# Layer one's gate network in pixel quarters over strips of the array, its shifted copies made by DMA, and the norms' scale and shift on Pool

### What is the reference?

```python
# C = 256 channels, 32 groups; the gate network has C // 8 = 32 hidden channels
x = group_norm(hidden_states, pre_g, pre_b)
x = x + pos_emb
s1 = silu(conv2d(x, sa_w1, sa_b1, 0))        # 256 -> 32, 1x1
s2 = silu(conv2d(s1, sa_w2, sa_b2, 1))       # 32 -> 32, 3x3
spatial_weights = sigmoid(conv2d(s2, sa_w3, sa_b3, 0))   # 32 -> 1, 1x1
spatial_enhanced = x * spatial_weights
sh = group_norm(x, norm_g, norm_b).reshape(b, c, S).transpose(0, 2, 1)
...
combined = jnp.concatenate([standard_out, multi_out], axis=-1)
fused = silu(combined @ ff_w1.T + ff_b1) @ ff_w2.T + ff_b2
final = fused @ out_w.T + out_b
final = final.transpose(0, 2, 1).reshape(b, c, h, w)
final = group_norm(final, post_g, post_b)
return final + residual
```

### What does the change do?

- c1 is computed once and no longer three times: the image is cut in four quarters of 256 pixels, each in a strip of 32 columns of the array, so that its result lies on 128 partitions (4 quarters x 32 channels) x 256 pixels. c2 is laid out in the same way, c3 takes its four quarters from strips of rows. Tanh and VectorE's steps between them work on 128 x 256 in place of 96 or 32 x 1024.
- VectorE writes the three shifted copies as three tiles of 128 x 256 (`shifted`), and twelve DMAs on the sync queue (32 partitions x 1 KB each) bring them into `s1`, where c2 reads 96 partitions.
- c2 moves from behind step 9 to behind step 11, c3 from 12 to 14; ScalarE's tanh jobs go from 6, 10, 13 to 6, 12, 15.
- In all three norms, Pool computes scale and shift behind its power step (four steps in a row on Pool); VectorE stops at the variance.

```diff
+def group_variance(dve, n, small, gn_step, slots, job, eps):
+    step = gn_steps(dve, n, gn_step)
+    slots.wait_full(dve, n, job)
+    averages = slots.tile(job)[:, 0:2 * CK].rearrange("p (a c) -> p a c", c=CK)
+    step(dve.tensor_copy(small[:, GN_GROUP_MEAN:GN_GROUP_SQUARE + 1], averages), 6)
+    dve.sem_inc(slots.free_sem(job), 1)
+    step(dve.tensor_tensor(small[:, GN_MEAN2], small[:, GN_GROUP_MEAN], small[:, GN_GROUP_MEAN], ALU.mult), 7)
+    step(dve.scalar_tensor_tensor(out=small[:, GN_VAR], in0=small[:, GN_GROUP_SQUARE], scalar=eps, in1=small[:, GN_MEAN2],
+                                  op0=ALU.add, op1=ALU.subtract), 8)
...
-    front_after = {1: "stat_pre", 4: "stat_norm", 5: "c1", 9: "c2", 12: "c3"}
-    front_vec_steps = ["x0_0", "x0_1", "sh0", "sh1", "u1", "s1_0", "s1_1", "s1_2", "u2", "s2"]
+    front_after = {1: "stat_pre", 4: "stat_norm", 5: "c1", 11: "c2", 14: "c3"}
+    gate_after = (6, 12, 15)
+    front_vec_steps = ["x0_0", "x0_1", "sh0", "sh1", "u1", "g1_0", "g1_1", "g1_2", "u2", "s2"]
     vec_steps = (["gate", "msh0", "msh1"] + ["norm_0", "norm_1", "norm_2", "norm_3"]
...
-        wc1 = weights(CK, 3 * F)
+        wc1 = weights(CK, F)
         wc2 = weights(3, F)
-        wc3 = weights(1, P)[0:F, 0]
+        wc3 = weights(1, P)[:, 0]
...
+        shifted = uu[:, QUARTER:].rearrange("p (j y x) -> p j y x", j=3, x=W)
+        s1_flat = x[0:3 * F].rearrange("p a n -> p (a n)")
...
         stored = sig("stored", 16, 16)
-        gn = [(sig(f"gn{i}_step", GN_STEPS), sig(f"gn{i}_rstd", 1)) for i in range(3)]
+        gn = [(sig(f"gn{i}_step", 8), sig(f"gn{i}_scaled", 4, 4)) for i in range(3)]
+        gn_weights = [(pre_g, pre_b), (norm_g, norm_b), (post_g, post_b)]
...
-        padded = sig("padded", 2)
+        padded = sig("padded", 4)
+        spread = sig("spread", 12 * 16)
+        first_quarters = sig("first_quarters", 3)
...
+            def spread_pixels(n):
+                sp.wait_ge(front_vecs.sem, front_vecs.done(n, "g1_2"))
+                for j in range(3):
+                    for q in range(P // F):
+                        at = W + q * QUARTER + 1 - j
+                        sp.dma_start(s1_flat[j * F:(j + 1) * F, at:at + QUARTER],
+                                     uu[q * F:(q + 1) * F, (j + 1) * QUARTER:(j + 2) * QUARTER]).then_inc(spread.sem, 16)
...
+                if follows:
+                    spread_pixels(n + 1)
...
-            def rstd(i, n):
-                step, ready = gn[i]
-                pool.wait_ge(step.sem, step.at(n, 8))
-                pool.tensor_tensor(small[i][:, GN_RSTD], small[i][:, GN_VAR], minus_half[:], ALU.pow).then_inc(ready.sem, 1)
+            def scaling(i, n):
+                moments, scaled = gn[i]
+                gamma, beta = gn_weights[i]
+                def step(instruction, k):
+                    instruction.then_inc(scaled.sem, 1)
+                    pool.wait_ge(scaled.sem, scaled.at(n, k))
+                pool.wait_ge(moments.sem, moments.at(n, 8))
+                step(pool.tensor_tensor(small[i][:, GN_RSTD], small[i][:, GN_VAR], minus_half[:], ALU.pow), 1)
+                step(pool.tensor_tensor(small[i][:, GN_SCALE], small[i][:, GN_RSTD], gamma, ALU.mult), 2)
+                step(pool.tensor_tensor(small[i][:, GN_MOVED], small[i][:, GN_GROUP_MEAN], small[i][:, GN_SCALE], ALU.mult), 3)
+                step(pool.tensor_tensor(small[i][:, GN_SHIFT], beta, small[i][:, GN_MOVED], ALU.subtract), 4)
             def borders(n):
                 pool.wait_ge(front_vecs.sem, front_vecs.done(n, "x0_1"))
                 pool.sem_inc(padded.sem, 1)
                 pool.memset(s1, 0.0).then_inc(padded.sem, 1)
-                pool.wait_ge(padded.sem, padded.at(n, 2))
+                pool.memset(shifted[:, 0, :, W - 1:W], 0.0).then_inc(padded.sem, 1)
+                pool.memset(shifted[:, 2, :, 0:1], 0.0).then_inc(padded.sem, 1)
+                pool.wait_ge(padded.sem, padded.at(n, 4))
...
                         raise_sums(n, g, t)
                 if follows:
-                    rstd(0, n + 1)
+                    scaling(0, n + 1)
...
-                        rstd(1, n + 1)
+                        scaling(1, n + 1)
                 if follows:
                     pool.wait_ge(added[0].sem, added[0].at(n, len(adds[0])))
                     ones_in_stack(n + 1)
-                rstd(2, n)
+                scaling(2, n)
...
             def first_norm(n):
-                act.wait_ge(gn[0][0].sem, gn[0][0].at(n, GN_STEPS))
+                act.wait_ge(gn[0][1].sem, gn[0][1].at(n, 4))
                 for c in range(CK):
                     affine(0, n, x, x0, c, front_acts)
-            def tanh(n, job, rows, bias, sem):
+            def tanh(n, job, rows, cols, bias, sem):
                 slots.wait_full(act, n, job)
-                act.activation(th[0:rows], slots.tile(job)[0:rows], ACT.Tanh, scale=0.5, bias=hvec[0:rows, bias:bias + 1]).then_inc(sem, 1)
+                act.activation(th[0:rows, 0:cols], slots.tile(job)[0:rows, 0:cols], ACT.Tanh, scale=0.5, bias=hvec[0:rows, bias:bias + 1]).then_inc(sem, 1)
             def gate_net(n, layer):
                 if layer == 1:
-                    tanh(n, "c1", 3 * F, 0, front_acts.sem)
+                    tanh(n, "c1", P, QUARTER, 0, front_acts.sem)
                 elif layer == 2:
-                    act.wait_ge(front_vecs.sem, front_vecs.done(n, "s1_2"))
-                    tanh(n, "c2", F, 1, front_acts.sem)
+                    act.wait_ge(front_vecs.sem, front_vecs.done(n, "g1_2"))
+                    tanh(n, "c2", P, QUARTER, 1, front_acts.sem)
                 else:
                     act.wait_ge(front_vecs.sem, front_vecs.done(n, "s2"))
-                    tanh(n, "c3", P, 2, slots.free_sem("c3"))
+                    tanh(n, "c3", P, N, 2, slots.free_sem("c3"))
...
                             first_norm(n + 1)
-                        if i in (6, 10, 13):
-                            gate_net(n + 1, (6, 10, 13).index(i) + 1)
+                        if i in gate_after:
+                            gate_net(n + 1, gate_after.index(i) + 1)
...
-                    linear(n, job, [wc1[:, c] for c in range(CK)], [x0[:, c] for c in range(CK)], rows=3 * F)
+                    slots.wait_free(pe, n, job)
+                    for c in range(CK):
+                        for q in range(P // F):
+                            mm = pe.matmul(slots.tile(job)[q * F:(q + 1) * F, 0:QUARTER], wc1[:, c], x0[:, c, q * QUARTER:(q + 1) * QUARTER],
+                                           start=c == 0, stop=c == CK - 1, tile_position=(0, q * F))
+                    mm.then_inc(slots.full_sem(job), 1)
                 elif job == "c2":
-                    pe.wait_ge(front_vecs.sem, front_vecs.done(n, "s1_2"))
-                    linear(n, job, [wc2[0:3 * F, dy] for dy in range(3)],
-                           [s1[:, dy:dy + H].rearrange("p y x -> p (y x)") for dy in range(3)], rows=F)
+                    pe.wait_ge(spread.sem, spread.at(n, 12 * 16))
+                    slots.wait_free(pe, n, job)
+                    for dy in range(3):
+                        for q in range(P // F):
+                            own = s1[:, dy + q * QUARTER // W:dy + (q + 1) * QUARTER // W].rearrange("p y x -> p (y x)")
+                            mm = pe.matmul(slots.tile(job)[q * F:(q + 1) * F, 0:QUARTER], wc2[0:3 * F, dy], own,
+                                           start=dy == 0, stop=dy == 2, tile_position=(0, q * F))
+                    mm.then_inc(slots.full_sem(job), 1)
                 elif job == "c3":
                     pe.wait_ge(front_vecs.sem, front_vecs.done(n, "s2"))
-                    linear(n, job, [wc3], [uu[0:F]])
+                    slots.wait_free(pe, n, job)
+                    for q in (0, 2, 1, 3):
+                        own = slice(q * F, (q + 1) * F)
+                        if q == 1:
+                            pe.wait_ge(first_quarters.sem, first_quarters.at(n, 2))
+                        mm = pe.matmul(slots.tile(job)[:, q * QUARTER:(q + 1) * QUARTER], wc3[own], uu[own, 0:QUARTER],
+                                       start=True, stop=True, tile_position=(q * F, 0))
+                        mm.then_inc(slots.full_sem(job) if q == 3 else first_quarters.sem, 1)
                 elif job[0] == "v":
...
-                group_norm(dve, n, x, stats, small[0], gn[0][0], slots, "stat_pre", gn[0][1], EPS, pre_g, pre_b)
+                group_moments(dve, n, x, stats, small[0], gn[0][0])
+                group_variance(dve, n, small[0], gn[0][0], slots, "stat_pre", EPS)
                 for c in range(CK):
                     dve.wait_ge(front_acts.sem, front_acts.done(n, f"aff{c}"))
                     front_step(dve.tensor_tensor(x0[:, c], x0[:, c], pos[:, c], ALU.add))
                 dve.wait_ge(front_vecs.sem, front_vecs.done(n, "x0_1"))
```

(47 more changed lines are left out.)

### What did one profiled run look like?

One profiled execution on the slowest core, in us unless ns is written; L12 is line 12 of the kernel. 1 busy time (PEld: TensorE's weight loads), 2 busy tenths in 40 slices (PEclk: granted clock), 3 DMA queues, 4 the chain that ended last, 5 costly groups with the idle time before them and its releaser, 6 DMA issues. The chain is left out here.

```text
span 3965.3 us, 40164 instructions
## 1 busy us (share of the span) xinstructions
PE 3430.2 (87%) x13616; PEld 2025.6 (51%) x13616; DVE 2445.4 (62%) x2174; ACT 1410.5 (36%) x1487; POOL 1471.6 (37%) x701
## 2 busy tenths in 40 slices
PE   5899899899899889899899996999999699387876
PEld 2444444444444444444444453777777588265654
DVE  2756756756756666656656653777777533466766
ACT  1352452452442442442442442222222122244443
POOL 1453452452452452452452461233332200133334
PEclk8999999999999999999999997999999799598988
DMA  2431432432432432432422421000000200201000
GB/s 83 100 98 52 109 91 55 105 91 57 104 91 61 106 84 63 107 82 69 102 81 74 96 70 44 22 32 21 21 21 32 100 1 1 111 22 43 21 32 32
DMA packets 66203, 256.42 MB, mean 65 GB/s; under 512 B 10848, under 2 KB 11872, under 8 KB 58592
## 3 DMA queue, kind: packets, MB, share of 16 engines
q1 hardware_dynamic: 50016, 170.15, 13.7%
q0 software_dynamic: 16000, 83.89, 10.2%
HBM read 48.21 MB, written 33.55 MB: 21 GB/s over the span
## 5 line engine op out<-in xcount | busy, mean ns | idle before, releaser
L1074 DVE TENSOR_REDUCE l_mcol<-l_slot 128x1 f32<-128x1024 f32 x640 | 770.3, 1222 | 456.0 <-PE l_slot L773 450.6
L773 PE MATMUL l_slot<-l_stack 96*128 96x512 f32 (+2 forms) x2304 | 757.8, 452 | 91.0 <-ACT l_probs L633 51.5
L633 ACT ACTIVATE l_probs<-l_slot 128x1024 f32<-128x1024 f32 x640 | 630.5, 1022 | 572.7 <-PE l_slot L773 296.9
L528 POOL TENSOR_TENSOR l_sums<-l_sums,l_probs 128x1024 f32<-128x1024 f32 x256 | 656.0, 2563 | 184.3 <-ACT l_probs L633 175.4
L773 PEld LDWEIGHTS l_slot<-l_stack 96*128 96x128 f32 (+2 forms) x2304 | 411.3, 197 | 515.7 <-ACT l_probs L633 195.4
L911 PE MATMUL l_out<-l_probs,l_v 128*128 128x512 f32 x512 | 251.4, 617 | 29.1 <-ACT l_probs L633 29.1
L868 PE MATMUL l_out<-l_probs,l_v 128*32 128x512 f32 x2048 | 275.5, 613 | 0.0
L902 PE MATMUL l_slot<-l_stack 128*128 128x512 f32 x768 | 260.3, 447 | 0.0
L528 POOL TENSOR_TENSOR l_sums<-l_probs 128x1024 f32<-128x1024 f32 x48 | 114.1, 2377 | 242.6 <-ACT l_probs L633 213.3
L547 POOL TENSOR_TENSOR l_qm_km<-l_qm_km,l_combined 128x1024 fp32r<-128x1024 f32 x32 | 75.3, 2353 | 343.6 <-ACT l_combined L680 343.6
L2194 POOL TENSOR_TENSOR l_sum<-l_sum,l_probs 128x1024 f32<-128x1024 f32 x48 | 120.3, 2507 | 211.6 <-ACT l_probs_hi L2253 211.6
(11 more groups left out here) (275 smaller groups left out, 6169.3 us busy)
## 6 DMA issues: line engine op xcount, KB each, us to landing
l_stack<-l_probs SPq DMA_DIRECT2D x384, 128.0 KB, 2.7
l_sums<-l_probs POOLq DMA_DIRECT2D x48, 1024.0 KB, 7.1
l_x<-x SPq DMA_DIRECT2D x32, 1024.0 KB, 4.9
l_sums<-l_probs POOLq DMA_DIRECT2D x48, 512.0 KB, 4.6
l_stack<-l_combined SPq DMA_DIRECT2D x16, 1024.0 KB, 6.2
l_stack<-l_qm_km SPq DMA_DIRECT2D x16, 1024.0 KB, 4.6
l_sums<-l_probs SPq DMA_DIRECT2D x8, 1024.0 KB, 5.1
l_combined<-x SPq DMA_DIRECT2D x8, 1024.0 KB, 6.1
```

The lines of the kernel that those rows point to most:

```text
L528: pool.tensor_tensor(dst, dst if t > 1 else pr[:, tile_at[hd, 0] % RING], pr[:, tile_at[hd, t] % RING], ALU.add)\
L633: act.activation(pr[:, e % RING], slots.tile(f"s_{hd}_{t}")[:], ACT.Exp, scale=scale).then_inc(exped.sem, 1)
L773: mm = pe.matmul(out, l, r[:, h * HALF:(h + 1) * HALF], start=i == 0, stop=i == len(left) - 1)
L1074: dve.tensor_reduce(mcol[:, i, t:t + 1], slots.tile(job)[:], AX.X, ALU.max).then_inc(slots.free_sem(job), 1)
```

### What were the times without the change?

| | before |
|---|---|
| median of 3 runs | 3974.86 us (3970.86 to 3977.18) |
| profiled execution: its own time / span in the trace | 3966.97 / 3965.3 us |
| granted TensorE clock, mean | 0.943 of full |
| TensorE busy | 3430.2 us (87%) |
| VectorE busy | 2445.4 us (62%) |
| Pool busy | 1471.6 us (37%) |
| ScalarE busy | 1410.5 us (36%) |
| copies of 128 KB on the sync queue, issue to landing | 2.7 us median |

### What did the forecast say?

TensorE was taken as the bound: 5.5 us from strips, 2.2 of stall and perhaps 1 of slow products, together 8.7 us per image, times seven 61 us. Expected 3914 us, 3888 to 3950 in 8 of 10 cases.

### Faster or slower?

New time over old: 0.970, so faster.

| | before | after |
|---|---|---|
| median of runs | 3974.86 us (3970.86 to 3977.18) | 3855.63 us (3851.45 to 3857.41) |
| ratio to before, 95% interval | | 0.970 (0.968 to 0.972) |
| profiled execution: its own time / span | 3966.97 / 3965.3 us | 3857.41 / 3855.7 us |
| granted TensorE clock, mean | 0.943 | 0.953 |
| TensorE busy | 3430.2 us | 3342.4 us (87%) |

The kernel became 3.0% faster, 119 us by the medians and 110 us between the two profiled executions. A fourth run of before took 6686.32 us and counts neither in its median (with it, 3976.02 us) nor in the ratio.

The account below looks back on a forecast made before the run.

Parts of the forecast that it names:

- That TensorE is the bound where the gate network is woven in: Second sixteen-step stretch of each of the first seven images: TensorE hardly idles outside one stall, and other engines wait for it.
- What the quarter strips save: First and second convolution on TensorE, 3.6 and 5.3 us per image: 4.6 to 6.7 us go, say 5.5.
- column time: First and second convolution: with four strips side by side a quarter of the column time is left, 0.9 and 1.3 us.
- weight loads of 109 ns set the pace: First and second convolution: 16 and 24 instructions, each with a 32-column load, make 1.7 and 2.6 us.
- The third product, taken as nothing: Third convolution of the gate network on TensorE: its saving was counted as nothing.
- The stall behind the first norm: TensorE idles 4.15 us per image; with four Pool steps of 0.84 us, 2.2 us go, perhaps 1 us of slow products.
- Nothing at the loop return: Return of the image loop: the prediction had no term for it.
- That the transfers are hidden: Twelve transfers before the second convolution: 7.9 us to issue, 11 us with landing; it starts 15 us behind its input.
- That the reciprocals come in time: VectorE's reciprocals behind the second convolution end about 4 us before TensorE needs them, so little is given back.
- That gain and transfers cancel ahead of the loop: Ahead of the image loop: gain and added transfers about cancel.

### Why was the prediction wrong: two terms too small and one missing?

The kernel went from 3974.9 to 3855.6 us. The direction was right; the forecast of 3914 us, with 3888 as its lower bound, had 61 us where 119 came. The main cause is TensorE's own time per image: it fell in three places, and the forecast had two of them, both too small: 50 us from the gate network's products, 31 us at the first norm, and 21 us, not forecast, at the return of the image loop.

- **That TensorE is the bound where the gate network is woven in: right.** When the old column time was put back on TensorE alone, with VectorE's and ScalarE's work light, 6.1 of the 6.3 us added per image reached the fusing products, 43 of the 50.6 us that the kernel took more.
- **What the quarter strips save, forecast as 5.5 us per image: 6.9 us.** The three products went from 10.9 to 4.1 us. The step that failed was the middle between "column time" and "weight loads of 109 ns set the pace": c1's 16 loads would be 1.7 us end to end and the second convolution's 24 would be 2.6, but the two took 1.07 and 1.50 us, close to the 0.9 and 1.3 us of their columns. The Trainium skill ("TensorEngine Tiling (Array Packing)", section "Key Properties") says that tiles can load weights and multiply in parallel; by that rule the column time counts, and the trace agrees. The third product, taken as nothing, gave 0.5 us. Over seven images, with 0.3 us of a wait that vanished, it is 50 us.
- **The stall behind the first norm, forecast as 3.2 us per image: 3.5 to 5.1 us.** Pool's small steps were priced at 0.84 us each after its power step. The power takes 0.71 us, but a multiplication of the same size 0.20, one every 0.27. The chain went from 5.6 to 1.6 us and TensorE's stop from 4.15 to 0.18, 4.0 us less where 2.2 were forecast. With the stop went the half-clock stretch behind it (a product of 3.78 us became 1.98), forecast as 1 us. By difference it was worth 1.1 us in three images and 2.6 in four. Against that stands a new stop of 1.5 us, which the forecast did not have: VectorE's additions of the position embedding now run beside Pool's sums, take 5.72 us in place of 2.36, and TensorE waits for the norm behind them. The first score of the wide heads to c1 is 4.4 us shorter on average, 30.6 us over seven images. With scale and shift back on VectorE in the changed kernel, 3.6 us per image came back; with scale and shift on Pool in the old kernel, on top of moved loops, the time fell by 28.6 us.
- **Nothing at the loop return: the step that was missing.** In the kernel before, TensorE stopped 1.66 to 2.11 us behind the first three products of each of six loop returns, waiting for nothing that the profile shows, and in four of the six the products behind ran at half the clock (in one return 0.50 granted over 4 us). In the changed kernel the stops are 0.17 to 0.74 us, and the stretch is 3.5 us shorter, 21 us over six. The change brought this by accident: it puts twelve products more ahead of TensorE's loop and makes VectorE's program shorter, which moves both loops in their instruction streams. With twelve throw-away products alone ahead of TensorE's loop, TensorE's stop was gone, but VectorE then showed one of 1.07 to 1.27 us at the same return, and the old kernel took 3971.8 us against 3974.1. With twelve throw-away products and 64 throw-away writes ahead of the loops, and nothing else, neither engine stopped, and the old kernel took 3940.7 us against 3966.1, 25.4 us less. With 52 throw-away products, which move TensorE's loop on by 208 instructions so that with the 48 of the change it lies 256 further, the changed kernel had stops of 1.93 to 2.65 us again and took 3886.4 us. The Trainium skill ("Runtime: NRT & Kernel Launch", section "Instruction fetch mechanics") says that a taken jump whose target is outside the window held makes the engine fetch that page by DMA before it goes on, in blocks of 256 instructions; the trace agrees in so far as 7 packets of kind "instruction", of 8 and 16 KB, run in 10 us around a loop return and none where the last image begins without a jump, and the stop came back at the same product after 256. It is not shown that the engine waits for one of them: kernels without the stop have such packets at the return too (6 in the changed kernel), and "issue" says only that no wait is known. Nor is a period of 256 shown, as only starts of 0, 48 and 256 were run.
- **That the transfers are hidden: right.** Twelve took 7.55 us to issue (7.9 forecast), and c2 started 14.3 us behind its input (15 forecast) without a wait.
- **That the reciprocals come in time: right, with less room.** 4 us of slack were forecast, 0.95 are there; VectorE waits 7.75 us for c2, and nothing was given back.
- **That gain and transfers cancel ahead of the loop: wrong by 6 us.** The first image's scores started at 142.2 us instead of 148.2. That is the gate network's part: with the new gate network and the old norms they started at 140.8 us, with the old gate network and the new norms at 149.9.

The terms add up to 50 + 31 + 21 + 6 = 108 us of the 110.7 us by which the two traces differ in layer one. The medians differ by 119 us, as the profiled execution of before, 3967.0 us, was shorter than the other three. What stays open is how a loop's place maps to the stop: making TensorE's loop 28 instructions longer, its start unmoved, also brought a stop, 1.45 to 1.86 us, at another product. VectorE's loop was never moved alone, so its share of the 25.4 us is open too.

### What carries over to other kernels?

Look at each loop return in the timeline: a stop put down to "issue" between two instructions without a wait, on any engine, can be moved away by a few instructions ahead of the loop (here 48 of TensorE and 64 of VectorE), and must be cured on all engines that stop before the time shows it; a change that adds or removes instructions can bring or take such a stop, so compare the return before crediting the change. Price a stop of TensorE with the slow products behind it, not by its length alone. Price small steps on Pool by a row of the same operation: a power is no measure for a multiplication. When a chain gets shorter, look at what its later steps now run beside: here 4.0 us of stop went and 1.5 us came back a few steps on.

### What did the runs show of the hardware beyond that?

- VectorE stops at its loop return too: 1.05 to 1.27 us between two maxima whose inputs were ready, and it vanished with 64 instructions put ahead of its loop.
- Small operations of VectorE can take as long as Pool's large ones that run beside them. Before, a multiplication of 128x2 took 2.31 us at the first norm, from 864.86, beside an addition of Pool of 2.35 us from 864.80, and 0.16 us at the last norm, where Pool was idle. After, three shifted copies of 128x256 took 6.93 us in the same place, 2.3 us each, where the same form of step behind the second convolution took 0.43 with Pool idle. The Trainium skill ("GPSIMD Engine Reference", section "Specifications") says that Pool shares its SBUF interfaces with VectorE, with contention where a VectorE instruction has two SBUF inputs; these steps have two. Shrinking the copies to a quarter therefore saved VectorE nothing there: the three of 32x992 in the old kernel took 4.59 us, with Pool idle for most of it, and ahead of the loop the new ones take 1.08 us. That was off TensorE's path, but the additions of the position embedding (5.72 us beside Pool, 2.36 without) were on it.
